# Low halves of the embedded rows by VectorE, and gate biases by three-row matmuls, in a language-model tower

## The edit

The scaled fp32 copy of the transposed rows (`rowsT`) goes. ScalarE writes the rounded high half in one copy per PSUM block, and VectorE makes the low half from PSUM in one instruction, `src * SX - high`, into a buffer that is now double. GpSimd no longer makes the low halves nor `h1`; ScalarE copies `h1`, and makes the high half of the normalized rows. The decoder's weights are split in 13 pieces by ScalarE and VectorE between the half steps of the encoder's last block of its first half; GpSimd did this after its embedding work. The biases come as columns, are split in three bf16 parts and turned into three rows by matmuls against an identity; the seeds of the gates read three partitions where they read 128, 125 of them zero. The output bias is seeded in the projection of each chunk by one further three-row matmul; the experts' last bias is seeded with three rows as well.

```diff
             def embed(h, r, q, t, n, x):                      # ScalarE
                     if h == 3:
-                        nc.scalar.activation(rowsT[0:D, 4 * P:5 * P], pB[0:D, 0:P], ACT.Copy, scale=SX)
-                        nc.scalar.activation(rT_hi[0:D, q, 4 * P:5 * P], pB[0:D, 0:P], ACT.Copy, scale=SX).then_inc(e_r4, SEED)
+                        nc.scalar.activation(rT_hi[0:D, q, 4 * P:5 * P], pB[0:D, 0:P], ACT.Copy, scale=SX).then_inc(e_hi4, SEED)
                     if h == 5:
                         act.wait_ge(e_tr, c + SEED * 7)
-                        nc.scalar.activation(rowsT[:, 0:2 * P], pA[:, 0:2 * P], ACT.Copy, scale=SX)
-                        nc.scalar.activation(rT_hi[:, q, 0:P], pA[:, 0:P], ACT.Copy, scale=SX)
+                        nc.scalar.activation(rT_hi[:, q, 0:2 * P], pA[:, 0:2 * P], ACT.Copy, scale=SX).then_inc(e_hi, SEED // 2)
                     if h == 6:
-                        nc.scalar.activation(rT_hi[:, q, P:3 * P], pA[:, P:3 * P], ACT.Copy, scale=SX)
-                        nc.scalar.activation(rowsT[:, 2 * P:3 * P], pA[:, 2 * P:3 * P], ACT.Copy, scale=SX)
+                        act.wait_ge(e_lo, c + SEED * 6 + SEED // 2)
+                        nc.scalar.activation(rT_hi[:, q, 2 * P:4 * P], pA[:, 2 * P:4 * P], ACT.Copy, scale=SX).then_inc(e_hi, SEED // 2)
...
             def embed(j, i, q, t, n):                         # GpSimd
-                    nc.gpsimd.tensor_tensor(rT_lo[:], rowsT[:], rT_hi[:, 1 - q, :], ALU.subtract).then_inc(e_split, SEED)
...
-                    nc.gpsimd.tensor_tensor(h1[:, bass.ds(chunk, 1), :].rearrange("p c d -> p (c d)"), hx[:], bob[:], ALU.add).then_inc(e_h1, SEED)
...
+            def low_rows(q, cols, src, rows_k, done_, by):    # VectorE
+
+                v.scalar_tensor_tensor(out=rT_lo[0:rows_k, q, cols], in0=src, scalar=SX, in1=rT_hi[0:rows_k, q, cols],
+                                       op0=ALU.mult, op1=ALU.subtract).then_inc(done_, by)
...
+                    if t:
+                        dve.wait_ge(e_hi4, c + 2 * SEED)
+                        low_rows(q, slice(4 * P, 5 * P), pB[0:D, 0:P], D, e_r4, SEED)
...
+                if t:
+                    if h == 5:
+                        dve.wait_ge(e_hi, c + SEED + SEED // 2)
+                        low_rows(q, slice(0, P), pA[:, 0:P], P, e_lo, SEED // 2)
+                    if h == 6:
+                        dve.wait_ge(e_hi, c + 2 * SEED)
+                        low_rows(q, slice(P, 2 * P), pA[:, P:2 * P], P, e_lo, SEED // 2)
+                    if h == 7:
+                        low_rows(q, slice(2 * P, 4 * P), pA[:, 2 * P:4 * P], P, e_split, SEED)
...
             z = z_of(d, r, half, 0, SEED)                     # TensorE, seed_input
-            mm(z, bpart[:, ENC_B[d], cols], ones[:, 0:SEED * B], start=r in (0, 3))
+            mm(z, bpart[:, (4 * d + r) * H:(4 * d + r + 1) * H], ones[0:PARTS, 0:SEED * B], start=r in (0, 3))
             mm(z, hi[:, WF + d, cols], x)
             mm(z, lo[:, WF + d, cols], x)
...
-                            mm(pA[:, 0:D], h_hi, hi[:, WO, 0:D], start=True)
+                            mm(pA[:, 0:D], ones[0:PARTS, :], bpart[:, BO_COL:BO_COL + D], start=True)
+                            mm(pA[:, 0:D], h_hi, hi[:, WO, 0:D])
...
-                            mm(pD[:, 0:NE * D], ones[:], bpart[:, E3_B, 0:NE * D], start=True)
+                            mm(pD[:, 0:NE * D], ones[0:PARTS, :], bpart[:, E3_COL:E3_COL + NE * D], start=True)
```

More of the change, by code:

```diff
@@ L38, with tower @@
 SW = 256.0
-BODY = 1
 LEAD = 6
+PARTS = 3
+NB = 12
+BO_COL = 8 * H
+E3_COL = 9 * H
 LEAST = -1.0e30
-def tower(nc, ids, table, conv_w, conv_b, w_in, u_in, b_in, wd, ud, bd, wo, bo,
-          r_w1, r_b1, r_w2, r_b2, e_w1, e_b1, e_w2, e_b2, e_w3, e_b3, out):
+def tower(nc, ids, table, conv_w, conv_b, w_in, u_in, bias, bias_d, wd, ud, wo,
+          r_w1, r_b1, r_w2, r_b2, e_w1, e_b1, e_w2, e_b2, e_w3, out):
     with ExitStack() as ctx:
@@ L59, in tower @@
         lo = sb("lo", [P, 8, 4 * H], F16)
[L60 to L64, removed]
+        bcol = sb("bcol", [P, NB])
+        bdcol = sb("bdcol", [P, 4])
+        brest = sb("brest", [P, NB])
+        bcol3 = sb("bcol3", [P, NB, PARTS], BF16)
+        bpart = sb("bpart", [PARTS, NB * P], BF16)
+        identb = sb("identb", [P, P], BF16)
         ones = sb("ones", [P, P], BF16)
@@ L71, in tower @@
         convb = sb("convb", [P, D])
-        bob = sb("bob", [P, D])
         w1 = sb("w1", [P, PAIRS + 1, P])
@@ L142, in tower @@
         pC, pD = z_igo[1]
+        b_rows = (z_igo[0][1], z_igo[1][1], z_f[1])
         s_ids = sem("s_ids")
@@ L151, in tower @@
         s_idx = sem("s_idx")
-        s_zero = sem("s_zero")
-        s_scaled = sem("s_scaled")
+        s_whi = sem("s_whi")
+        s_bias = sem("s_bias")
+        s_dec = sem("s_dec")
+        s_dhi = sem("s_dhi")
+        s_col = sem("s_col")
+        s_row = sem("s_row")
+        s_bpart = sem("s_bpart")
+        s_identb = sem("s_identb")
         s_prep = sem("s_prep")
@@ L161, in tower @@
         e_r4 = sem("e_r4")
-        e_evac = sem("e_evac")
+        e_hi4 = sem("e_hi4")
+        e_hi = sem("e_hi")
+        e_xnhi = sem("e_xnhi")
         e_idx = sem("e_idx")
         e_split = sem("e_split")
+        e_lo = sem("e_lo")
         e_conv = sem("e_conv")
@@ L220, in tower @@
         UF, UB, UD, WF, WB, WDF, WDB, WO = range(8)
-        ENC_B, DEC_B, E3_B = (0, 1), 2, 3
-        SMALL = 16 * 10
+        DEC_PIECES = [(j, slice(k * P, (k + 1) * P)) for j in (UD, WDF, WDB) for k in range(4)] + [(WO, slice(0, D))]
         FFW = 16 * 11
@@ L232, in _ @@
             sp.dma_start(convb[:], conv_b.rearrange("(a d) -> a d", a=1).broadcast_to([P, D])).then_inc(s_conv, 16)
-            sp.dma_start(bob[:], bo.rearrange("(a d) -> a d", a=1).broadcast_to([P, D])).then_inc(s_conv, 16)
-            for j, w in ((UF, u_in[0]), (UB, u_in[1]), (UD, ud)):
+            sp.dma_start(bcol[:], bias).then_inc(s_small, 16)
+            sp.dma_start(bdcol[:], bias_d).then_inc(s_bias, 16)
+            for j, w in ((UF, u_in[0]), (UB, u_in[1])):
                 sp.dma_start(raw[:, j, :], w).then_inc(s_lstm, 16)
@@ L238, in _ @@
                     sp.dma_start(raw[q * D:(q + 1) * D, j, :], w).then_inc(s_lstm, 16)
[L239 to L248, removed]
+            sp.dma_start(raw[:, UD, :], ud).then_inc(s_dec, 16)
+            sp.dma_start(raw[:, WDF, :], wd[0:H, :]).then_inc(s_dec, 16)
+            sp.dma_start(raw[:, WDB, :], wd[H:2 * H, :]).then_inc(s_dec, 16)
+            sp.dma_start(raw[:, WO, 0:D], wo).then_inc(s_dec, 16)
+            sp.wait_ge(s_const, 12)
             sp.dma_start(w1[0:D, 0:PAIRS, :].rearrange("p j (q h) -> p (j q) h", q=2), e_w1.rearrange("e d h -> d e h")).then_inc(s_ffw, 16)
@@ L289, in wait_apart, with embed @@
                 pool.wait_ge(count, n)
[L291 to L297, removed]
-                    nc.gpsimd.tensor_tensor(rT_lo[:], rowsT[:], rT_hi[:, 1 - q, :], ALU.subtract).then_inc(e_split, SEED)
+            def embed(j, i, q, t, n):
                 if n:
-                    chunk = i + 2 if q == 0 else NCH - 3 - i
-                    wait_apart(e_hx, SEED * (j + 5))
-                    nc.gpsimd.tensor_tensor(h1[:, bass.ds(chunk, 1), :].rearrange("p c d -> p (c d)"), hx[:], bob[:], ALU.add).then_inc(e_h1, SEED)
                     if t:
@@ L340, in _ @@
                 for q in range(2):
-                    embed(2 * i + q, i, q, True, True, True)
+                    embed(2 * i + q, i, q, True, True)
             for j in range(NCH - 8, NCH - 4):
[L343 to L368, removed]
+                embed(j, j // 2, j % 2, False, True)
             def ffn(i):
@@ L432, in embed, with dec_hi, pair @@
                     act.wait_ge(e_xnT, c + SEED * 4)
+                    if t:
+                        act.wait_ge(e_r4, c + SEED * 7)
                     nc.scalar.activation(xT[:, bass.ds(col, P)], pB[:, P:P + P // 2].bitcast(F16), ACT.Copy).then_inc(e_xT, SEED)
-            def pair(i, t, x):
+            def dec_hi(k):
+                if k < len(DEC_PIECES):
+                    j, cols = DEC_PIECES[k]
+                    if k == 0:
+                        act.wait_ge(s_dec, 16 * 4)
+                    nc.scalar.activation(hi[:, j, cols], raw[:, j, cols], ACT.Copy, scale=S / HS).then_inc(s_dhi, 1)
+            def pair(i, t, n, x, prep=False):
                 for s in range(STEPS):
@@ L439, in pair @@
                         act_step(d, s, zi[d], zf[d], af[d], ai[d], ao[d], i + s + 1)
-                        embed(2 * (s % SEED) + d, i, s // SEED, t, x[s // SEED])
+                        embed(2 * (s % SEED) + d, i, s // SEED, t, n, x[s // SEED])
+                        if prep:
+                            dec_hi(2 * s + d)
                         act_cell(d, at[d], dc[d], i + s + 1)
-            act.wait_ge(s_const, 4)
             for j in range(-LEAD, 0):
                 for h in range(8):
```

(192 more changed lines are left out.)

62 lines of the change are left out of this document (27 added, 35 removed).

## What the kernel has to compute

```python
gathered = emb[clip(x[..., None] + offsets, 0, INP_SIZE - 1)]      # 16 x 512 x 9 x 64
h = einsum('btkh,ohk->bto', gathered, W) + b
def step(carry, xw):                                               # 16 x 128 state
    h, c = carry
    i, f, g, o = split(xw + h @ U, 4)
    c = sigmoid(f) * c + sigmoid(i) * tanh(g)
    h = sigmoid(o) * tanh(c)
x = layernorm(h)
h_fwd, h_bwd = lstm(x @ Wf + bf, Uf), lstm(x @ Wb + bb, Ub, reverse=True)
dec = lstm(broadcast(concat(h_fwd, h_bwd)) @ Wd + bd, Ud, return_sequences=True)
h = h + dec @ Wo + bo
h = h + moe(layernorm(h))                                          # 6 experts, 2 taken, biases b1, b2, b3
```

## Where the time went without the edit

| what | before |
|---|---|
| time, median of 3 | 1956.43 us |
| the profiled execution: its time, its span | 1957.23 us, 1955.4 us |
| TensorE, VectorE, ScalarE, GpSimd busy | 83%, 74%, 57%, 20% of the span |
| first gate of the recurrence on ScalarE | starts at 44.59 us |
| from one `rstd` on GpSimd to the next (one chunk, eight half steps) | 300.59 to 308.92 us |
| 580 to 600 us: TensorE matmuls | 338 |
| granted TensorE clock | 1.000 |

### Its profile

How to read it: one execution, slowest core, us unless ns; L and a number is a source line. 1 busy time by engine, 2 the same in 40 slices (tenths; PEclk the granted TensorE clock), 3 DMA queues, 4 the chain that set the end, 5 groups by cost and what they waited for, 6 DMA issues and landing times.

```text
span 1955.4 us, 77899 instructions
## 1 busy us (share of the span) xinstructions
PE 1615.7 (83%) x25141; PEld 1305.2 (67%) x25141; DVE 1438.0 (74%) x9765; ACT 1108.2 (57%) x8906; POOL 387.2 (20%) x488
## 2 busy tenths in 40 slices
PE   4889888889868888888886888888888888888887
PEld 2777777777756666666665666666676766666665
DVE  5888888888876666666665777777777777777776
ACT  3677767777645555555554554545454555454544
POOL 5444444443340000000000111111111111111111
DMA  3111111111000000000000000000000000000000
GB/s 99 37 36 36 31 36 36 36 36 30 25 2 1 0 0 0 0 0 0 0 0 1 3 2 3 2 3 2 3 2 3 2 3 2 3 3 2 3 2 4
DMA packets 17616, 23.84 MB, mean 12 GB/s; under 512 B 12577, under 2 KB 12581, under 8 KB 17582
## 3 DMA queue, kind: packets, MB, share of 16 engines
q0 software_dynamic: 5120, 18.88, 3.4%
q1 hardware_dynamic: 12462, 4.54, 1.0%
HBM read 21.32 MB, written 2.10 MB: 12 GB/s over the span
## 4 chain that ended last, share of the span: by engine, by line
DVE 37%; PE 31%; ACT 22%; issue 9%; DVEq 0%; POOL 0%; ACTq 0%; POOLq 0%
PE z_igo_f L513 10%; DVE csf L848 8%; ACT tcf L399 7%; DVE hhif L853 6%; PE z_f_f L513 6%; DVE hhib L853 5%; DVE gfcf L842 5%; PE pB L513 5%; ACT gff L391 4%; ACT tcb L399 4%; PE z_igo_b L513 4%; DVE csb L848 3%; PE pA L584 2%; DVE h32b L855 2%; DVE h32f L855 2%
## 5 line engine op out<-in xcount | busy, mean ns | idle before, releaser
L399 ACT ACTIVATE tcf<-csf 128x16 f32<-128x16 f32 x1024 | 223.4, 218 | 348.3 <-DVE csf L848 345.4
L513 PEld LDWEIGHTS z_igo_f<-hhif,hi 128*128 128x128 f16 x3072 | 222.2, 105 | 286.7 <-DVE hhif L853 273.4
L513 PE MATMUL z_igo_f<-hhif,hi 128*128 128x16 f16 x3072 | 312.0, 182 | 109.7 <-DVE hhif L853 52.3
L391 ACT ACTIVATE gff<-z_f_f 128x16 f32<-128x16 f32 x1024 | 185.1, 181 | 280.6 <-PE z_f_f L513 267.3
L853 DVE SCALAR_TENSOR_TENSOR hhif<-gof,tcf 128x16 f16<-128x16 f32 x1024 | 181.4, 177 | 168.4 <-ACT tcf L399 133.2
L513 PE MATMUL z_igo_f<-hhif,lo 128*128 128x16 f16 x3072 | 288.5, 175 | 0.0
L842 DVE TENSOR_TENSOR gfcf<-gff,csf 128x16 f32<-128x16 f32 x1024 | 176.1, 172 | 150.1 <-ACT gff L391 143.8
L853 DVE SCALAR_TENSOR_TENSOR hhib<-gob,tcb 128x16 f16<-128x16 f32 x512 | 161.8, 316 | 115.5 <-ACT tcb L399 111.0
L848 DVE TENSOR_TENSOR_SCAN csf<-gif,gfcf 128x32 f32<-128x32 f32 x1024 | 227.5, 222 | 24.4
L513 PE MATMUL z_igo_f<-hlof,hi 128*128 128x16 f16 x3072 | 233.9, 175 | 0.0
L513 PE MATMUL z_igo_b<-hhib,hi 128*128 128x16 f16 x1536 | 155.5, 182 | 93.5 <-DVE hhib L853 58.6
(11 more groups left out here) (216 smaller groups left out, 6298.3 us busy)
## 6 DMA issues: line engine op xcount, KB each, us to landing
out_h<-yout SPq DMA_DIRECT2D x64, 32.0 KB
rows<-in_table,idx_c POOLq DMA_INDIRECT x62, 3.5
raw<-in_L_attn_Wd SPq DMA_DIRECT2D x2, 256.0 KB, 6.6
raw<-in_L_attn_Uf SPq DMA_DIRECT2D x1, 256.0 KB, 4.0
raw<-in_L_attn_Ub SPq DMA_DIRECT2D x1, 256.0 KB, 4.6
raw<-in_L_attn_Ud SPq DMA_DIRECT2D x1, 256.0 KB, 5.7
raw<-in_L_attn_Wf SPq DMA_DIRECT2D x2, 128.0 KB, 6.8
raw<-in_L_attn_Wb SPq DMA_DIRECT2D x2, 128.0 KB, 6.7
```

Source lines behind the costliest of these rows:

```text
L391: a.activation(gf[d][:], z_f[d][:, k * B:(k + 1) * B], ACT.Sigmoid, scale=1 / S).then_inc(af_, 1)
L399: nc.scalar.activation(tc[d][:], cs[d][:, :, 1], ACT.Tanh).then_inc(at_, 1)
L513: return nc.tensor.matmul(o, l, r, start=start, stop=True, skip_group_check=True)
```

## Measured

New time over old: 0.9842, so faster.

The changed kernel takes 1924.92 us (median of four runs, 1924.3 to 1925.34) against 1955.89 us before: the ratio is 0.9842, with a 95% interval of 0.983 to 0.9854, or 31 us less. That is the balance of a larger gain and a larger loss, and the stages show both. The table takes the starts of the forward state update (`hhif`, one a step) from VectorE's timeline of the two profiled runs; eight steps of the encoder go with two embedded chunks, eight of the decoder with one chunk of output rows. Steps are counted from 1 in each of the two.

What follows compares the result with a forecast made beforehand. VectorE and ScalarE were taken to bound the first 540 us, TensorE nearly full behind them and taking back the freed stall. 1956 - 9 - 8 + 10 + 3 = 1952, leaned to 1950 us; range 1900 to 1980 us.

Steps and rivals of the forecast that it cites:

- the sum: Whole kernel: 1956 - 9 - 8 + 10 + 3 = 1952 us, leaned lower to 1950 us.
- what makes a chunk take 8.33 us and not 7.12: Embedded chunks: GpSimd's 1.38 us subtraction stretches VectorE's update to 1.30 us; removal frees about 65 us over 59 chunks.
- a three-row seed costs about 0.25 us of TensorE's time: Each half step: two changes between 128-row and 64-row operands cost about 0.25 us, eight pairs a chunk 2.0 us.
- +10 us: Embedded chunks: TensorE's work rises from about 6.5 to 8.5 us, taking back the freed stall, for +10 us.
- +3 us allowed: Half steps without embedding: TensorE idles about 0.3 us, which just takes the pair of changes in; 3 us allowed.
- About 9 us ahead of the first gate: Start of the kernel: preparation ahead of the first gate at 44.59 us shortens by about 9 us.
- 8 us where the decoder's weights were prepared by GpSimd: A 20 us window, TensorE's matmuls cut from 338 to 239: spreading the weights' preparation gains about 8 us.
- The other side: Pair costs 0.05 us beyond slack in all 1,024 half steps: 1990 us; no pause: near 1885; slower had chance 0.29.

## Review

### Why the prediction was right or wrong

The main cause, outright: taking the low-half subtraction (1.38 us) and a shorter addition (0.32 us) off GpSimd frees about 1.1 us in each chunk of 128 embedded rows, and the three-row bias seeds (the matmuls that write a gate's bias ahead of its step) take back more than half of what the whole change frees. With all seeds widened to 128 rows, three of them bias and 125 zero, and the same matmuls in the same order, the changed kernel took 1866.72 us; as it stands it takes 1924.92 us, and the kernel before 1955.89 us (1958.15 us where the widened form was measured). So without the three-row matmuls the change would bring some 90 us; with them, 31.

The forecast was 1950 us, with 1900 to 1980 us as its range and a lean to faster; 1924.92 us lies in the range, but 25 us from the stated time, and two steps of the sum were off in opposite ways. That the distance is no larger is in part luck: the looped chunks alone came out 37 us better than the sum had them, and a decoder loss of 17 us that stood at nothing in the sum hid almost half of it.

- *A GpSimd instruction holds up VectorE's update for its own length, and that is what makes a chunk take 8.33 us and not 7.12.* Right in the main. A GpSimd subtraction of the same shape on spare tiles, put into the form with 128-row seeds, took the time from 1866.72 to 1912.44 us and made an update beside it last 1.14 us instead of 0.18, ending with it; no semaphore leads from the one to the other. A chunk grew by 0.80 us. The Trainium skill, SBUF — State Buffer, section "Who interferes with whom", says that a VectorE instruction with two SBUF inputs contends with a GpSimd instruction that reads SBUF, and that of two which contend the second to start is blocked until the first has ended. The trace agrees: the update reads two SBUF tiles, started 0.28 us after GpSimd's instruction and ended 0.03 us after it. A chunk of the kernel before took 8.41 us on average (half of 16.82), 1.11 us more than the 7.30 us with 128-row seeds, and the stall was not all of it: 0.12 us lay in the step behind, where VectorE's instruction ran beside GpSimd's addition. The new low-half instructions on VectorE, 0.29 to 0.40 us each, cost little: of the 0.18 us between 7.30 us and the undisturbed 7.12 us, some 0.16 us are the step at the loop's turn, which takes 2.09 us instead of 1.78 once in two chunks.
- *A change between 128 rows and fewer makes matmuls start about 0.17 us apart, so a three-row seed costs about 0.25 us of TensorE's time.* Right in kind and nearly in size: 0.11 us ahead of the seed and 0.16 us behind it, 0.32 us from the recurrence's last group to the input product where the 128-row form takes 0.10, that is 0.22 us a seed. The Trainium skill, TensorEngine Tiling (Array Packing), section "Key Properties", says that changing the tiling mode drains TensorE. The 0.11 and 0.16 us, against 0.03 us in the 128-row form, agree with that; no run here shows the drain itself.
- *TensorE's own work in a chunk is 6.5 us, with the seeds 8.5 us, so the chunks become no shorter than today, +10 us.* This is the step that failed, on a term of the sum that was too large. TensorE does become the bound (by the profile never idle from 150 to 300 us, and alone on the chain of waits from 200 to 217 us), but its chunk takes 7.91 us (half of 15.81). Eight seeds of 0.22 us are 1.76 us of it and not 2.0, so by this estimate its other work is about 6.15 us and not 6.5, which was an estimate with no row of its own. What I had read as work held some waiting. In the kernel before, the recurrence's second group waits for the low half of the state:

```profile
300.21 0.17 PE L513 MATMUL z_f_f<-hhif,lo 128*128 128x16 f16 x1
300.29 0.20 PE L513 MATMUL z_f_f<-hlof,hi 128*128 128x16 f16 x1
```

These starts are 0.08 us apart, and 0.03 us in the changed kernel, where TensorE comes late. Eight times the difference is 0.4 us, an estimate that is close to the missing 0.35. So the looped chunks did not lose 10 us but gained 27.1 us: the update of step 224 of the encoder's 512, the end of 28 pairs of chunks, came 33.6 us earlier, 6.5 us of it from ahead of the first gate.
- *The decoder is not touched.* I had not priced its two three-row matmuls at all. They delay one step in eight by 0.28 us, 17.4 us in all. With 128-row seeds eight decoder steps fall from 14.13 to 13.78 us although the added matmul stays: it is the rows, not the matmul.
- *Steps without embedding have about 0.3 us of slack in a half step, which takes the pair of pauses in (+3 us allowed).* Right: putting three-row seeds alone into the kernel before left their eight steps at 14.52 us. The change even brought 4 us here, as the first step after a loop's turn takes 1.97 us, before 2.08; why was not looked into.
- *About 9 us ahead of the first gate, and 8 us where the decoder's weights were prepared by GpSimd.* It was 6.5 us, and 11.7 us from step 224 to step 256; of the latter, eight steps fell from 23.73 to 14.20 us when GpSimd's preparation no longer ran beside them, and the rest is the last embedded chunks. This is read from the two profiles; no run took this part of the change alone.
- *The other side: if three rows bring no pause, 1885 us; if they cost 0.05 us more than the slack everywhere, 1990 us.* The first is what the widened form shows, 1866.72 us; the sum's own terms, 1956 less 9, 8 and 65, would have said 1874. The second did not come, since slack is not shared out evenly: the pauses cost nothing in the steps without embedding and 0.08 us a half step where TensorE has become the bound (1.21 us over sixteen).

### What to carry to other kernels

Padding a small contraction with zero rows can be cheaper than leaving the rows out: matmuls of 64 rows start 0.05 us apart here just as those of 128 rows do, and what costs time is a change of the row count between neighbours, on both sides. Before moving work between engines, look for an off-path GpSimd instruction that runs beside a long-looking VectorE instruction; here the stall lasted as long as the two overlapped. And price an added pause at each place by what is waited for there: the same three-row seed was free in the steps without embedding, cost 0.04 us a half step in the kernel whose VectorE was still held up (half of 0.65 over eight), and 0.08 us where TensorE had become the bound (1.21 over sixteen).

### What the runs showed of the hardware that was not expected

The same seeds cost less where another stall was present: 0.65 us a block of eight steps beside GpSimd's stall, 1.21 us without it. The two stalls overlap in part: of the 0.65 us only 0.10 us fell into the two steps that hold GpSimd's stall, where the changed kernel lost 0.42 us of its 1.21. The seeds also shifted the stall there from the update to the instruction behind it (`h32b`, 1.38 us instead of 0.17); what that is worth was not measured.

The low-half instruction on VectorE, which reads PSUM and one SBUF tile, ran beside GpSimd without either being longer for it. With the GpSimd subtraction for nobody it lasted from 296.27 to 296.67 us and GpSimd's instruction from 296.35 to 297.74: 0.40 and 1.39 us, against 0.40 us in the changed kernel, with no such GpSimd instruction, and 1.38 us in the kernel before. VectorE's began first there; no run has it begin under GpSimd's.

The granted TensorE clock in the records went one way or the other without a visible effect on the time. Of the four runs of the changed kernel two show 0.505 of full speed (1925.34 and 1924.3 us) and two 1.0 (1924.82 and 1925.02 us). In the profiled one it stands at the lower of the two levels, 1.2 GHz, from 20 us on, TensorE having been busy for 6.06 of the 10 us before; and yet the recurrence's matmuls follow each other at 0.03 us there just as in the kernel before, whose record shows 2.4 GHz throughout.
